# Two-layer decoder on one core: the narrow causal score blocks of the diagonal share PSUM banks

## The chip, the cores and the metric

One core of a Trainium2 chip runs the whole program. The metric is the device time of one execution in microseconds (us). The engines are TensorE (PE, with its weight loads as PEld), VectorE (DVE), ScalarE (ACT), GpSimd (POOL) and the DMA queues, here those that SyncE (SP) and POOL start.

## What is computed

Input is x, 4 sequences of 1024 tokens and 256 channels, and a context of 77 tokens. Two layers follow each other, and each adds three things to x, all behind a layer norm: a causal self attention with 16 heads of 16 channels, a cross attention on the context, and a gated feed-forward part with quantised values. Only the two self attentions are touched by the change:

```
att = (q k^T) / sqrt(D) + slope * (key - query)      # layer 0, key <= query only
y   = softmax(att) v                                 # layer 0
Z = 2*log(|q k^T| + 1e-7) + log(scale) + G[query] - G[key]   # layer 1, key <= query only
P = exp(Z - rowmax(Z));  y = (P v) / sum(P)          # layer 1; G is the cumulative log of a gate
```

In layer 1, exp of 2*log is a square, so the kernel takes the absolute value of the score, adds a small number and squares it, and multiplies the decay (G[query] - G[key]) in apart.

## The kernel before

The work of an attention is cut into 32 groups, numbered n: two layers, 4 sequences, 4 groups of 4 heads (`HG`). The scores of a group stand with 128 keys on the partitions and up to 512 queries along a PSUM bank. A group has two halves of 512 queries. In half 0 there are 4 key tiles `kt` (of 128 keys), in half 1 there are 8. A key tile below the diagonal meets all 512 queries. The last four of a half, here called the first to fourth diagonal tile, meet 512, 384, 256 and 128 of them (`key_span`), since a query sees no later key. So a head has one fill of a PSUM bank for each key tile, and its width is 512, 384, 256 or 128 columns.

**Layer 0** (step `exp`). PE fills a bank with scores (L850) and adds the causal mask in the first 128 columns of a diagonal tile (L853). ACT takes the exponential into an SBUF buffer `prob` (L1740). Step `pv` multiplies it with the values (L866), one step for the 4 heads of a key tile.

**Layer 1** (step `power`). PE fills a bank (L918). Odd heads are emptied by DVE (absolute value by a bit mask, L1346), even ones by ACT (L1774). ACT squares all of them in place (step `square`, L1779). For a diagonal tile POOL then multiplies the first 128 columns by a decay (L1985), whose factors `decays` are made by PE (L906, L909) and ACT (L1764) at the start of each half. Step `weigh` multiplies with the values: the blocks off the diagonal (L936) need the square, and the block on the diagonal (L945) needs POOL's product. After the last `weigh` of a half ACT copies the sums out (L1674) and PE turns them (L773).

**Order.** Every engine works through one list of steps in order (`schedule`, `walk`). In it the attention is merged with a second stream of the sequence before: cross attention and feed-forward part. The merge goes by costs written beside the steps: a fill costs 0.85 per column, and `pause` steps hold a place for time. The second stream begins each cross attention and each feed-forward part with a cost of 8000 (`START_COST`) for its layer norm, during which only attention steps are in the list. A bank is given to fills from a ring of 8 in the order in which they come free, so PE waits for the engine that empties the fill that had the bank before. `prob` has 12 buffers, used in turn.

Of the kernel before, what the change touches and what calls it, by code (L numbers as in the profile page):

```python
# [150 lines left out]

def exponentials_steps(n):
    for half in range(2):
        keys = (half + 1) * TPB
        for kt in range(keys):
            for h in range(HG):
                yield ("exp", n, half, kt, h), 0 if h == HG - 1 else 0.85 * key_span(half, kt)[1]
            if kt >= 2:
                yield ("pv", n, half, kt - 2), 0
            yield ("pause",), 0.85 * key_span(half, kt)[1]  # L160
        for kt in range(keys - 2, keys):
            yield ("pause",), 400
            yield ("pv", n, half, kt), 0
        yield ("out", n, half), 800
        yield ("normalise", n, half), 300


def powers_steps(n):
    for half in range(2):
        keys = (half + 1) * TPB  # L170
        yield ("v_decayed", n, half), 0
        for h in range(HG):
            yield ("diag_decay", n, half, h), 300
        last = None
        for kt in range(keys):
            for h in range(HG):
# [6 lines left out]
                yield ("pause",), 0.85 * key_span(half, kt)[1]  # L183
        yield ("square", n, half, *last), 0
        for kt in range(keys - 2, keys):
# [248 lines left out]

def emptied_by(step):

    if step[0] == "power":
        return "vector" if step[4] % 2 else "scalar"
# [3 lines left out]
class Places:  # L442
# [4 lines left out]
    def __init__(self, order):  # L447
# [35 lines left out]
        for step in order:  # L483
            if step[0] in ("pv", "weigh"):
                made_by = "exp" if step[0] == "pv" else "power"
                for h in range(HG):
                    self.user_of_prob[self.prob[(made_by, *step[1:], h)]] = self.result[step]
# [14 lines left out]
def build(nc, x, ctxt, w, consts, out):  # L502
# [4 lines left out]
    with ExitStack() as ctx:  # L507
# [149 lines left out]
        def group_done(n):  # L657
            return places.result[("pv" if n < BATCH * NG else "weigh", n, 1, NT - 1)]
# [98 lines left out]
        def diag_number(n, half, kt, h):  # L757

            return (n - BATCH * NG) * NT * HG + kt * HG + h + 1
# [8 lines left out]
        def tensor_program(e):  # L768
# [75 lines left out]
            def exp(n, half, kt, h):  # L844
                bank = bank_of("exp", n, half, kt, h)
                s = n % 2
                q0, width = key_span(half, kt)
                go.wait_ge(SQ_here[s], operands_here(n))
                go.wait_ge(*free("exp", n, half, kt, h))
                mm = e.matmul(bank[:, 0:width], SK[s][0:L0_ROWS, h, kt * P:(kt + 1) * P], SQ[s][0:L0_ROWS, h, q0:q0 + width],  # L850
                              start=True, stop=True)
                if q0 == kt * P:
                    mm = e.matmul(bank[:, 0:P], ident_bf[:, :], mask_kq[:, 0, :], start=False, stop=True,  # L853
                                  skip_group_check=True)
                mm.then_inc(results, 1)

            def pv(n, half, kt):
# [5 lines left out]
                for h in range(HG):  # L863
                    go.wait_ge(*empty("exp", n, half, kt, h))
                    pr = prob[places.prob["exp", n, half, kt, h] % NPROB]
                    mm = e.matmul(bank[h * STRIP:(h + 1) * STRIP, HALF - width:HALF],  # L866
                                  head_strip(V_all, kt, g * HG + h), pr[:, 0:width], start=kt == 0,
                                  stop=kt == (half + 1) * TPB - 1)
# [44 lines left out]
            def power(n, half, kt, h):  # L913
                bank = bank_of("power", n, half, kt, h)
                s = n % 2
                q0, width = key_span(half, kt)
                go.wait_ge(*free("power", n, half, kt, h))
                e.matmul(bank[:, 0:width], SK[s][0:L1_ROWS, h, kt * P:(kt + 1) * P], SQ[s][0:L1_ROWS, h, q0:q0 + width],  # L918
                         start=True, stop=True).then_inc(results, 1)

            def weigh(n, half, kt):
# [8 lines left out]
                probs = [prob[places.prob["power", n, half, kt, h] % NPROB] for h in range(HG)]  # L930
                for k in range(first, width // P):
                    t = q0 // P + k
                    for h in range(HG):
                        go.wait_ge(squared, nth["square", n, half, kt, h] + 1)
                        go.wait_ge(v_decayed, decayed_tiles(n, t))
                        mm = e.matmul(near[h * STRIP:(h + 1) * STRIP, c0 + k * P:c0 + (k + 1) * P],  # L936
                                      head_strip(V_decayed[t % TPB], kt, h), probs[h][:, k * P:(k + 1) * P],
                                      start=kt == 0 and k == first, stop=True, skip_group_check=True)
                if diag:
# [3 lines left out]
                    for h in range(HG):  # L943
                        go.wait_ge(diag_decayed, diag_number(n, half, kt, h))
                        mm = e.matmul(far[h * STRIP:(h + 1) * STRIP, c0:c0 + P], head_strip(V_all, kt, g * HG + h),  # L945
                                      probs[h][:, 0:P], start=True, stop=True)
# [209 lines left out]
        def vector_program(e):  # L1156
# [181 lines left out]
            def power(n, half, kt, h):  # L1338
                if h % 2 == 0:
                    return  # L1340
                number = places.prob["power", n, half, kt, h]
                bank = bank_of("power", n, half, kt, h)
                width = key_span(half, kt)[1]
                go.wait_ge(*full("power", n, half, kt, h))
                go.wait_ge(results, places.user_of_prob.get(number - NPROB, 0))
                e.tensor_scalar(prob[number % NPROB][:, 0:width].bitcast(I32), bank[:, 0:width].bitcast(I32), 0x7FFFFFFF,  # L1346
# [934 lines left out]
```

## Time and profile before

| | |
|---|---|
| median of 3 runs | 2924.71 us (2922.68 to 2928.16) |
| profiled execution | 2932.81 us |
| span of its records | 2931.5 us |
| PE / PEld busy | 2352.7 / 1369.7 us |
| DVE / ACT / POOL busy | 1935.4 / 1441.2 / 737.3 us |
| mean granted TensorE clock | 0.897 |

Busy time is time in which at least one instruction of the engine runs. The span ends with the last record; the profiled execution is 1.3 us longer than its span and 8.1 us longer than the median of the runs. The prediction works on the profiled execution and moves to the median at the end.

### The profile page before, as it was taken

Reading aid. Unit: us, or ns where it says so; the run is one execution under the profiler, and the core shown is the slowest. Engines: PE = TensorE matmul, PEld = TensorE weight load, DVE = VectorE, ACT = ScalarE, POOL = GpSimd, SP = SyncE. Lnnn points to the kernel's source line nnn. Section 1 sums busy time; section 2 is a strip of 40 time slices with the busy share of each in tenths; the row PEclk is TensorE's granted clock in tenths of the full one; section 3 lists DMA queues with packets and bytes.
Section 4 is the critical chain, followed back from the end, with each engine's and each line's share of the span. In section 5 each row is a group of like instructions: output and inputs, shape, how many; then the busy total and the mean of one; then the engine's idle time right before and its main releaser. Section 6 shows DMA issues by size and latency. Waiting matters only on the chain. (4 is left out here: it accounts for less than half of the span.)

```text
span 2931.5 us, 42556 instructions
## 1 busy us (share of the span) xinstructions
PE 2352.7 (80%) x15457; PEld 1369.7 (47%) x15518; DVE 1935.4 (66%) x4962; ACT 1441.2 (49%) x3177; POOL 737.3 (25%) x1088
## 2 busy tenths in 40 slices
PE   4897879877798777688879877887987698879767
PEld 2443435534455433344445444544555355546545
DVE  2754577677476788666856578666755676577567
ACT  2455434434434343344555566645854566657411
POOL 0010012100022002220024332444434344446323
PEclk8898889979899897899889889888999899989889
DMA  6344321112402112311211221121121221220000
GB/s 170 71 114 95 91 82 34 35 45 49 134 22 46 46 22 61 88 31 45 47 37 35 51 51 27 40 63 35 32 50 36 62 45 40 44 54 8 27 30 15
DMA packets 95374, 154.69 MB, mean 53 GB/s; under 512 B 12062, under 2 KB 79782, under 8 KB 88542
## 3 DMA queue, kind: packets, MB, share of 16 engines
q1 hardware_dynamic: 87358, 120.85, 18.2%
q0 software_dynamic: 7808, 31.13, 3.5%
q8 instruction: 123, 2.02, 0.3%
q14 instruction: 85, 0.70, 0.1%
HBM read 102.92 MB, written 49.02 MB: 52 GB/s over the span
## 5 line engine op out<-in xcount | busy, mean ns | idle before, releaser
L1740 ACT ACTIVATE prob<-bank 128x512 f32<-128x512 f32 (+3 forms) x768 | 344.3, 499 | 356.2 <-PE bank L853 179.8
L1779 ACT ACTIVATE prob<-prob 128x512 f32<-128x512 f32 (+3 forms) x768 | 369.2, 525 | 111.0 <-DVE prob L1346 109.4
L1291 DVE CUSTOM_DVE_ANT_0 bank<-bank,mask_qk 128x128 f32<-128x128 f32 (+3 forms) x512 | 245.4, 505 | 153.3 <-PE bank L834 152.3
L1985 POOL TENSOR_TENSOR prob<-prob,Y 128x128 f32<-128x128 f32 x512 | 241.6, 493 | 260.0 <-ACT prob L1779 258.5
L834 PE MATMUL bank<-SK,SQ 102*128 102x512 bf16 (+3 forms) x768 | 228.0, 358 | 89.7 <-issue 25.4
L850 PE MATMUL bank<-SQ,SK 105*128 105x512 bf16 (+3 forms) x768 | 245.3, 353 | 51.6 <-DMA SQ<-max_dram 13.2
L1038 PE MATMUL bank<-arena 128*128 128x385 f32 (+2 forms) x640 | 252.6, 522 | 31.0 <-DMA arena<-VO_dram 25.9
L1066 PE MATMUL bank<-arena 128*128 128x256 f32 (+1 forms) x960 | 258.1, 396 | 2.9 <-ACT arena L1867 2.9
L1346 DVE TENSOR_SCALAR prob<-bank 128x512 int32<-128x512 int32 (+3 forms) x384 | 201.7, 548 | 59.8 <-PE bank L918 58.5
L918 PE MATMUL bank<-SQ,SK 96*128 96x512 bf16 (+3 forms) x768 | 205.3, 345 | 40.6 <-DVE prob L1346 34.9
L1674 ACT ACTIVATE arena<-bank 128x256 f32<-128x256 f32 (+5 forms) x260 | 132.5, 513 | 186.6 <-PE bank L773 62.4
L773 PE MATMUL bank<-ident,arena 128*128 128x128 f32 (+4 forms) x772 | 134.6, 302 | 108.7 <-POOL arena L2030 39.9
L1066 PEld LDWEIGHTS bank<-arena 128*128 128x128 f32 (+1 forms) x960 | 181.9, 198 | 63.3 <-issue 29.1
L1774 ACT ACTIVATE prob<-bank 128x512 f32<-128x512 f32 (+3 forms) x384 | 187.9, 489 | 40.9 <-PE bank L918 40.8
L1121 PE MATMUL bank<-arena 128*128 128x352 f32 x512 | 183.4, 489 | 25.2 <-ACT arena L1674 20.1
L2030 POOL TENSOR_TENSOR arena<-arena 128x704 f32<-128x704 f32 (+1 forms) x92 | 109.1, 1186 | 373.8 <-DVE arena L1541 221.8
L2018 POOL TENSOR_TENSOR arena<-arena 128x616 f32<-128x616 f32 (+1 forms) x64 | 88.0, 1375 | 433.3 <-DVE arena L1450 433.3
L1295 DVE TENSOR_REDUCE row_max<-bank 128x1 f32<-128x512 f32 x256 | 175.7, 686 | 16.6 <-PE bank L834 16.4
L1436 DVE TENSOR_REDUCE arena<-bank 128x6 f32<-128x462 f32 (+1 forms) x160 | 85.9, 537 | 141.6 <-PE bank L1038 141.4
L834 PEld LDWEIGHTS bank<-SK,SQ 102*128 102x128 bf16 x768 | 73.8, 103 | 217.2 <-issue 60.7
L866 PE MATMUL bank<-prob,V 128*32 128x512 f32 (+3 forms) x1536 | 170.2, 529 | 0.6 <-DVE arena L1440 0.4
L773 PEld LDWEIGHTS bank<-ident,arena 128*128 128x128 f32 (+4 forms) x772 | 93.6, 150 | 163.2 <-DVE arena L1452 74.0
(206 smaller groups left out, 4508.2 us busy)
## 6 DMA issues: line engine op xcount, KB each, us to landing
qk_dram<-qk_parts SPq DMA_DIRECT2D x128, 192.0 KB, 2.8
SQ<-qk_dram SPq DMA_DIRECT2D x32, 384.0 KB
SK<-qk_dram SPq DMA_DIRECT2D x32, 384.0 KB
SQ<-qk_dram SPq DMA_DIRECT2D x32, 256.0 KB
SK<-qk_dram SPq DMA_DIRECT2D x32, 256.0 KB
A_dram<-arena SPq DMA_DIRECT2D x48, 154.0 KB
VO_dram<-arena SPq DMA_DIRECT2D x48, 154.0 KB
arena<-fp_gu_dram POOLq DMA_DIRECT2D x4, 1408.0 KB, 6.5
```

The costliest lines, as they stand in the source:

```text
L773: return e.transpose(bank[0:columns, at:at + rows], src, ident[0:rows, 0:rows])
L834: e.matmul(bank[:, 0:width], SQ[s][0:MAX_ROW, h, t * P:(t + 1) * P], SK[s][0:MAX_ROW, h, k0:k0 + width], start=True, stop=True).then_inc(r ...
L850: mm = e.matmul(bank[:, 0:width], SK[s][0:L0_ROWS, h, kt * P:(kt + 1) * P], SQ[s][0:L0_ROWS, h, q0:q0 + width], start=True, stop=True)
L918: e.matmul(bank[:, 0:width], SK[s][0:L1_ROWS, h, kt * P:(kt + 1) * P], SQ[s][0:L1_ROWS, h, q0:q0 + width], start=True, stop=True).then_inc ...
L1038: mm = e.matmul(bank[:, 0:n * M], xT[:, t % 2, c, :], A[:, c, h0 * M:(h0 + n) * M], start=c == 0, stop=c == CC - 1)
L1066: mm = e.matmul(bank[:, 0:C], pT[0:m, k, :], VO[0:m, k, :], start=k == 0, stop=k == nk - 1)
L1291: masked = e.tensor_tensor_reduce(bank[:, 0:width], bank[:, 0:width], mask_qk[:, HALF - width:HALF], 1.0, NEG, ALU.add, ALU.max, to)
L1346: e.tensor_scalar(prob[number % NPROB][:, 0:width].bitcast(I32), bank[:, 0:width].bitcast(I32), 0x7FFFFFFF, None, ALU.bitwise_and).then_in ...
L1740: e.activation(prob[number % NPROB][:, 0:width], bank[:, 0:width], ACT.Exp).then_inc(scalar_emptied, 1)
L1774: e.activation(prob[number % NPROB][:, 0:width], bank[:, 0:width], ACT.Abs).then_inc(scalar_emptied, 1)
L1779: e.activation(pr, pr, ACT.Square, bias=EPS_POW / 2, scale=0.5).then_inc(squared, 1)
L1985: e.tensor_tensor(pr[:, 0:P], pr[:, 0:P], decays[h][:, k * P:(k + 1) * P], ALU.mult).then_inc(diag_decayed, 1)
```

## The change

The widths 384 and 128 make 512, and so do 256 and 256. The changed kernel fills one bank with both. The bank of a head's second diagonal tile takes the same head's fourth tile in its last 128 columns. The bank of the third tile takes 256 columns of one head and 256 of the next. So a half has 10 diagonal fills in place of 16, all 512 wide, and ACT, DVE and POOL have one instruction for each of these. PE has the same matmuls as before, of the same widths. POOL's instruction covers two blocks of 128 columns for the two new kinds of fill. The fourth tile's `pv` or `weigh` now stands behind the second's, and the third tile's is the last of the half. In the diff, `d` is the first diagonal tile.

```diff
+def fills_of(half):
+    return [(i, h) for i in range(half * TPB + 2) for h in range(HG)] + [(half * TPB + 2, h) for h in range(0, HG, 2)]
+def pieces_of(half, i, h):
+    d = half * TPB
+    if i <= d:
+        return [(i, h, 0, HALF)]
+    if i == d + 1:
+        return [(d + 1, h, 0, 3 * P), (d + 3, h, 3 * P, P)]
+    return [(d + 2, h + j, j * 2 * P, 2 * P) for j in range(2)]
...
 def powers_steps(n):
...
-        for kt in range(keys):
-            for h in range(HG):
-                yield ("power", n, half, kt, h), 0
-                if last:
-                    yield ("square", n, half, *last), 0
-                last = (kt, h)
-                if h == HG - 1 and kt >= 2:
-                    yield ("weigh", n, half, kt - 2), 0
-                yield ("pause",), 0.85 * key_span(half, kt)[1]
-        yield ("square", n, half, *last), 0
-        for kt in range(keys - 2, keys):
+        before, last = None, half * TPB + 2
+        for i, h in fills_of(half):
+            yield ("power", n, half, i, h), 0
+            if before:
+                yield ("square", n, half, *before), 0
+            before = (i, h)
+            if h == (2 if i == last else HG - 1) and i >= 2:
+                for kt in key_tiles(half, i - 2):
+                    yield ("weigh", n, half, kt), 0
+            yield ("pause",), 0.85 * HALF
+        yield ("square", n, half, *before), 0
+        for i in range(last - 1, last + 1):
             yield ("pause",), 400
-            yield ("weigh", n, half, kt), 0
+            for kt in key_tiles(half, i):
+                yield ("weigh", n, half, kt), 0
...
+def squared_by_vector(half, i, h):
+    return h == 2 if i == half * TPB + 2 else h % 2 == 1
...
+            def power(n, half, i, h):          # tensor program; exp has the same loop
...
+                for kt, head, at, width in pieces_of(half, i, h):
+                    q0, _ = key_span(half, kt)
+                    mm = e.matmul(bank[:, at:at + width], SK[s][0:L1_ROWS, head, kt * P:(kt + 1) * P],
+                                  SQ[s][0:L1_ROWS, head, q0:q0 + width], start=True, stop=True)
+                mm.then_inc(results, 1)
...
-                e.activation(prob[number % NPROB][:, 0:width], bank[:, 0:width], ACT.Exp).then_inc(scalar_emptied, 1)
+                e.activation(prob[number % NPROB][:, :], bank[:, :], ACT.Exp).then_inc(scalar_emptied, 1)
...
+                if i == half * TPB:
+                    mine, factors = blocks[:, 0, :], decays[h][:, 0:P]
+                elif i == half * TPB + 1:
+                    mine, factors = blocks[:, 0:TPB:TPB - 1, :], decays[h].rearrange("p (a k) -> p a k", k=P)[:, 1:TPB:2, :]
+                else:
+                    go.wait_ge(*empty("diag_decay", n, half, h + 1))
+                    both = Y[:, 2 * h:2 * h + 4, :].rearrange("p a (c k) -> p (a c) k", k=P)
+                    mine, factors = blocks[:, 0:TPB:2, :], both[:, 2:2 * TPB:TPB, :]
...
-                e.tensor_tensor(pr[:, 0:P], pr[:, 0:P], decays[h][:, k * P:(k + 1) * P],
-                                ALU.mult).then_inc(diag_decayed, 1)
+                e.tensor_tensor(mine, mine, factors, ALU.mult).then_inc(diag_decayed, 1)
```

On PE, this is half 0 of the first group of the third sequence in layer 1, before the change (L918 are the scores, L936 and L945 the two kinds of product with the values, L773 on xn_b the start of the second stream's cross attention):

```order
L918 MATMUL bank<-SQ,SK 128x512 x4
L918 MATMUL bank<-SQ,SK 128x384 x4
L918 MATMUL bank<-SQ,SK 128x256 x4
L936 MATMUL bank<-prob,V_decayed 32x128 x12
L945 MATMUL bank<-prob,V 32x128 x4
L918 MATMUL bank<-SQ,SK 128x128 x4
L936 MATMUL bank<-prob,V_decayed 32x128 x8
L945 MATMUL bank<-prob,V 32x128 x4
L936 MATMUL bank<-prob,V_decayed 32x128 x4
L945 MATMUL bank<-prob,V 32x128 x8
L773 MATMUL bank<-ident,xn_b 128x128 x4
```

The same place on PE in the changed kernel, from the last of its four pairs of 384 and 128 on (scores are L968 there, the products L988 and L997, the transposes L820):

```order
L968 MATMUL bank<-SQ,SK 128x384
L968 MATMUL bank<-SQ,SK 128x128
L968 MATMUL bank<-SQ,SK 128x256 x4
L988 MATMUL bank<-prob,V_decayed 32x128 x12
L997 MATMUL bank<-prob,V 32x128 x4
L988 MATMUL bank<-prob,V_decayed 32x128 x8
L997 MATMUL bank<-prob,V 32x128 x8
L988 MATMUL bank<-prob,V_decayed 32x128 x4
L997 MATMUL bank<-prob,V 32x128 x4
L820 MATMUL bank<-ident,xn_b 128x128 x4
```

All score matmuls now stand ahead of the first product, and the third tile's products (the last L988 and L997) are the last.

On ACT, the end of the same half before the change (L1774 is the absolute value of a fill, L1779 the square, L1674 on outT the copy of the sums):

```order
L1774 ACTIVATE prob<-bank 128x256
L1779 ACTIVATE prob<-prob 128x256 x2
L1774 ACTIVATE prob<-bank 128x128
L1779 ACTIVATE prob<-prob 128x256
L1779 ACTIVATE prob<-prob 128x128
L1774 ACTIVATE prob<-bank 128x128
L1779 ACTIVATE prob<-prob 128x128 x3
L1674 ACTIVATE outT<-bank 128x384
```

And the end of it in the changed kernel (L1822, L1827 and L1724 in the same parts):

```order
L1822 ACTIVATE prob<-bank 128x512
L1827 ACTIVATE prob<-prob 128x512 x2
L1822 ACTIVATE prob<-bank 128x512
L1827 ACTIVATE prob<-prob 128x512 x3
L1724 ACTIVATE outT<-bank 128x384
```

In the whole half ACT has 5 absolute values and 10 squares in place of 8 and 16, and the last ones are 512 wide in place of 128.

## Rows read from the trace of the kernel before

**Rows 1.** Windows (layer 0's attention, layer 1's): PE, PEld, DVE, ACT, POOL busy; clock.

```profile
95.00:1450.00 1355.00, 1102.53 (x6098) 587.97 (x6117) 908.46 (x2567) 594.43 (x1277) 152.94 (x160) 0.89 0.25 60
1495.00:2745.00 1250.00, 1038.38 (x8495) 639.31 (x8534) 832.42 (x1911) 773.13 (x1749) 522.83 (x852) 0.91 0.18 41
```

**Rows 2.** Waits of PE in 1495 to 2745: us in total, times, longest.

```profile
PE bank L918 <- DVE prob L1346: 34.9, 12, 4.5
PE bank L802 <- DVE prob L1346: 23.4, 2, 11.7
...
PE bank L945 <- POOL prob L1985: 6.3, 12, 1.4
...
PE bank L936 <- ACT prob L1779: 3.3, 2, 2.9
```

**Rows 3.** The same for PEld, whose idle time also shows short stalls of PE.

```profile
PEld bank L945 <- POOL prob L1985: 23.8, 61, 1.6
PEld bank L936 <- ACT prob L1779: 22.4, 54, 3.2
```

**Rows 4.** PEld in layer 0, 95 to 1450: who waited for the exponential.

```profile
PEld bank L850 <- ACT prob L1740: 18.1, 23, 0.8
```

**Rows 5.** Groups by shape, ACT: busy us, mean ns, idle before.

```profile
L1779 ACT ACTIVATE prob<-prob 128x512 f32<-128x512 f32 x384 | 229.1, 632 | 58.6 <-DVE prob L1346 57.4
L1779 ACT ACTIVATE prob<-prob 128x384 f32<-128x384 f32 x128 | 65.2, 528 | 30.2 <-DVE prob L1346 29.9
L1779 ACT ACTIVATE prob<-prob 128x256 f32<-128x256 f32 x128 | 50.5, 417 | 16.7 <-DVE prob L1346 16.7
L1779 ACT ACTIVATE prob<-prob 128x128 f32<-128x128 f32 x128 | 33.6, 311 | 5.5 <-DVE prob L1346 5.4
L1774 ACT ACTIVATE prob<-bank 128x512 f32<-128x512 f32 x192 | 114.5, 597 | 21.2 <-PE bank L918 21.1
L1774 ACT ACTIVATE prob<-bank 128x128 f32<-128x128 f32 x64 | 17.6, 276 | 11.9 <-PE bank L918 11.9
L1740 ACT ACTIVATE prob<-bank 128x512 f32<-128x512 f32 x384 | 221.3, 599 | 259.9 <-PE bank L850 173.5 <-PE bank L853 83.9
L1740 ACT ACTIVATE prob<-bank 128x128 f32<-128x128 f32 x128 | 27.1, 289 | 24.9 <-PE bank L853 24.8
```

**Rows 6.** The same view, DVE's absolute value and POOL's products.

```profile
L1346 DVE TENSOR_SCALAR prob<-bank 128x512 int32<-128x512 int32 x192 | 127.7, 681 | 29.8 <-PE bank L918 29.4
L1346 DVE TENSOR_SCALAR prob<-bank 128x128 int32<-128x128 int32 x64 | 16.6, 284 | 16.5 <-PE bank L918 16.4
L1985 POOL TENSOR_TENSOR prob<-prob,Y 128x128 f32<-128x128 f32 x512 | 241.6, 493 | 260.0 <-ACT prob L1779 258.5
L2030 POOL TENSOR_TENSOR arena<-xn_b,arena 128x256 f32<-128x256 f32 x32 | 20.5, 639 | 53.0 <-DVE xn_b L1551 53.0
L2030 POOL TENSOR_TENSOR arena<-arena 128x704 f32<-128x704 f32 x68 | 94.3, 1386 | 213.4 <-DVE arena L1551 116.0 <-DVE arena L1541 90.9 <-DVE arena L1561 6.5
```

**Rows 7.** Timeline at the end of a half: start, us, what, [idle before].

```profile
2037.27 6.45 POOL L1985 TENSOR_TENSOR prob<-prob,Y 128x128 f32<-128x128 f32 x11
...
2038.49 0.39 PE L918 MATMUL bank<-SQ,SK 96*128 96x128 bf16 x4
...
2043.37 0.82 PE L945 MATMUL bank<-prob,V 128*32 128x128 f32 x4 [0.66 <-POOL prob L1985]
2044.12 1.13 PE L1141 MATMUL bank<-arena 128*128 128x256 f32 x4
```

**Rows 8.** Timeline of the half whose order stands above.

```profile
2157.52 0.99 PE L918 MATMUL bank<-SQ,SK 96*128 96x256 bf16 x3 [3.29 <-DVE prob L1346]
...
2169.05 2.31 PE L1038 MATMUL bank<-arena 128*128 128x308 f32 x4 [2.21 <-DMA arena<-VO_dram]
```

**Rows 9.** Chain that ended last: the same place in two successive sequences.

```profile
2154.75 14.16 DMA arena<-VO_dram
...
2485.71 14.48 DMA arena<-VO_dram
```

More of the change, by code:

```diff
@@ L432, in sums_ended @@
     return {"out": [("sum", *step[1:])], "out_both": [("near_sum", *step[1:]), ("far_sum", *step[1:])]}.get(step[0], [])
+def squared_by_vector(half, i, h):
+    return h == 2 if i == half * TPB + 2 else h % 2 == 1
 def emptied_by(step):
     if step[0] == "power":
-        return "vector" if step[4] % 2 else "scalar"
+        return "vector" if squared_by_vector(*step[2:]) else "scalar"
     return "scalar" if step[0] in EMPTIED_BY_ACT else "vector"
@@ L486, in __init__ @@
                 for h in range(HG):
-                    self.user_of_prob[self.prob[(made_by, *step[1:], h)]] = self.result[step]
+                    fill, _ = fill_of(*step[2:], h)
+                    self.user_of_prob[self.prob[(made_by, *step[1:3], *fill)]] = self.result[step]
 class Waits:
@@ L657, in group_done @@
         def group_done(n):
-            return places.result[("pv" if n < BATCH * NG else "weigh", n, 1, NT - 1)]
+            return places.result[("pv" if n < BATCH * NG else "weigh", n, 1, last_key_tile(1))]
         def front(l, b):
@@ L842, in max_rows_, with exp @@
                             ident_bf[:, :]).then_inc(results, 1)
-            def exp(n, half, kt, h):
-                bank = bank_of("exp", n, half, kt, h)
+            def exp(n, half, i, h):
+                bank = bank_of("exp", n, half, i, h)
                 s = n % 2
-                q0, width = key_span(half, kt)
                 go.wait_ge(SQ_here[s], operands_here(n))
[L849 to L854, printed above, removed]
+                go.wait_ge(*free("exp", n, half, i, h))
+                for kt, head, at, width in pieces_of(half, i, h):
+                    q0, _ = key_span(half, kt)
+                    mm = e.matmul(bank[:, at:at + width], SK[s][0:L0_ROWS, head, kt * P:(kt + 1) * P],
+                                  SQ[s][0:L0_ROWS, head, q0:q0 + width], start=True, stop=True)
+                    if q0 == kt * P:
+                        mm = e.matmul(bank[:, at:at + P], ident_bf[:, :], mask_kq[:, 0, :], start=False, stop=True,
+                                      skip_group_check=True)
                 mm.then_inc(results, 1)
@@ L911, in diag_decay @@
                 mm.then_inc(results, 1)
-            def power(n, half, kt, h):
-                bank = bank_of("power", n, half, kt, h)
+            def power(n, half, i, h):
+                bank = bank_of("power", n, half, i, h)
                 s = n % 2
[L916 to L919, printed above, removed]
+                go.wait_ge(*free("power", n, half, i, h))
+                for kt, head, at, width in pieces_of(half, i, h):
+                    q0, _ = key_span(half, kt)
+                    mm = e.matmul(bank[:, at:at + width], SK[s][0:L1_ROWS, head, kt * P:(kt + 1) * P],
+                                  SQ[s][0:L1_ROWS, head, q0:q0 + width], start=True, stop=True)
+                mm.then_inc(results, 1)
             def weigh(n, half, kt):
@@ L942, in weigh @@
                         go.wait_ge(*free("far_sum", n, half))
-                    for h in range(HG):
-                        go.wait_ge(diag_decayed, diag_number(n, half, kt, h))
+                    for h, (fill, at) in enumerate(fills):
+                        go.wait_ge(diag_decayed, diag_number(n, half, *fill))
                         mm = e.matmul(far[h * STRIP:(h + 1) * STRIP, c0:c0 + P], head_strip(V_all, kt, g * HG + h),
-                                      probs[h][:, 0:P], start=True, stop=True)
+                                      probs[h][:, at:at + P], start=True, stop=True)
                 mm.then_inc(results, 1)
@@ L1782, in out_both @@
                 c0 = 0 if half else P
-                go.wait_ge(results, places.result["weigh", n, half, (half + 1) * TPB - 1])
+                go.wait_ge(results, places.result["weigh", n, half, last_key_tile(half)])
                 if (n, half) == (BATCH * NG, 0):
@@ L1970, in v_decayed_ @@
                     if (n, half) != (BATCH * NG, 0):
-                        go.wait_ge(results, places.result["weigh", n + half - 1, 1 - half,
-                                                           (TPB if half else NT) - 1])
+                        go.wait_ge(results, places.result["weigh", n + half - 1, 1 - half, last_key_tile(1 - half)])
                     e.tensor_tensor(
```

113 lines of the change are left out of this document (62 added, 51 removed).

## The prediction, made before the changed kernel ran

> **What bounds the kernel now.** I read the windows first, one for each attention [rows 1]. In layer 0's attention PE is busy 1102.5 of 1355 us (81%), in layer 1's 1038.4 of 1250 us (83%). ACT, which the change relieves most, is busy 594 us (44%) and 773 us (62%). So PE, with its in-order list, is nearest to a bound, and its matmuls are the same before and after. What can be won are waits of PE, and in layer 1 there are 212 us in which PE stands still.
>
> The waits of PE in that window say for whom [rows 2]. The largest is L918, a score matmul that wants a bank which DVE's L1346 has not emptied: 34.9 us in 12 waits. It is not L1346 that is slow: at 2157.52 PE stands for 3.29 us [rows 8] while DVE works through a layer norm of the second stream that stands ahead of the absolute values in its list. The 23.4 us at L802 are two waits of 11.7 us of the gate's matmul behind a long chain of small DVE operations. Both are head-of-line waits on DVE and not counts of narrow blocks. The waits of the products on their own chain are L945 on POOL, 6.3 us, and L936 on the square, 3.3 us [rows 2].
>
> That view counts a matmul as busy until its modelled end, so short stalls vanish in it. PEld shows them: its loads for L945 stood 23.8 us behind POOL (61 times), those for L936 22.4 us behind ACT's square (54 times) [rows 3]. Together this is 46.2 us, over the 32 halves of layer 1 1.44 us each. The timeline shows one such end: the last narrow scores at 2038.49, and the last products at 2043.37 after several waits, since POOL has 11 products of 0.59 us in a row, 6.45 us [rows 7]. In layer 0 the same kind of stall is small: 18.1 us of PEld at L850 on the exponential [rows 4], in 23 waits, none of which shows as idle time of PE.
>
> **What the change removes, step by step.** It takes away instructions, not elements, so I price the fixed part of each.
>
> *Squares.* 384 narrow ones are busy 65.2 + 50.5 + 33.6 = 149.3 us; 192 of 512 columns at 229.1/384 = 0.597 us are 114.5 us [rows 5]. ACT saves 34.8 us.
>
> *Absolute values on ACT.* Busy 114.5/192 = 0.596 us at 512 columns and 17.6/64 = 0.275 us at 128 [rows 5]. A third of the difference, 0.107 us, is 128 columns, so 0.168 us is fixed. 96 fewer: 16.1 us.
>
> *Absolute values on DVE.* 0.665 and 0.259 us [rows 6], fixed part 0.124 us, 96 fewer: 11.9 us.
>
> *Exponentials.* 221.3/384 = 0.576 us and 27.1/128 = 0.212 us [rows 5], fixed part 0.090 us, 192 fewer: 17.3 us of ACT in layer 0.
>
> *POOL's products.* 512 at 0.472 us (241.6 us) become 128 of these and 192 on two blocks of 128 columns. The trace has no such two-block form. Its bounds are 0.64 us, the 256-wide L2030, and twice the single one, 0.944 us [rows 6]. The slope from 256 to 704 columns, (1.387 - 0.641)/448, gives 0.213 us for 128 columns more, so 0.685 us. I take 0.66 us, near the 256-wide row: 60.4 + 126.7 = 187 us, 54 us saved, and nothing saved at the upper bound. The Trainium skill (GPSIMD Engine Reference, section on elementwise cycle accounting) puts a two-input operation at about 2.6 cycles per element, by its own 1.2 GHz 0.28 us for 128 more, which is an estimate of 0.75 us for the pair and 37 us saved; the trace's slope is flatter.
>
> So in layer 1 ACT loses 50.9 us of 773, 1.6 us a half, and DVE 12 of 832. These are no gains yet.
>
> **What lies on the path.** Three kinds of place.
>
> (a) *The halves in which attention runs alone*, at the 8 starts of a cross attention or feed-forward part in layer 1. At the four feed-forward starts nothing else is in PE's list, and right behind the products it goes on at 2044.12 [rows 7]. There 11 products of POOL become about 6, 6.45 us become 4.0 us, and ACT is 1.6 us shorter. I take 2.0 us each, 8 us. At the four cross starts the saving is eaten: after the half PE stands until 2169.05 for the cross attention's weights [rows 8], and they arrive no sooner. 0 us. The wait of 3.29 us ahead of it stays as well, since the ring of banks comes round at the eighth fill either way and the DVE frees it at the same time.
>
> (b) *The other 24 halves.* The stall at the end of a half is a backlog: 4 narrow fills are planned at 4 x 109 units of the list's cost, and a sequence takes 2485.71 - 2154.75 = 331 us [rows 9] for the attention stream's 120,700 units (front 23,900, values 6,800, four groups of 22,500), so 2.74 ns a unit. The fourth tile's 435 units are 1.19 us, while ACT needs 4 x 0.262 + 2 x 0.275 = 1.6 us and POOL 4 x 0.472 = 1.9 us for it. After the change each 512-wide fill has 435 units, 1.19 us, against 0.9 us of ACT and 0.66 us of POOL, and no backlog builds. Against that stands a longer last chain. Before: 0.284 + 0.311 + 0.493 = 1.09 us from the last scores through absolute value, square and product. After: 0.681 + 0.632 + 0.66 = 1.97 us, 0.88 us more. But the last fill now stands 435 - 109 = 326 units earlier against the last products, 0.89 us, so the two cancel and the backlog's part is the gain. Of 1.44 us a half I take a third, 0.5 us, 12 us in all; the ends are 0 and 1.44 us.
>
> (c) *Layer 0.* No product is behind the square there and PE does not idle for ACT. 2 us, with 0 and 17 us as ends.
>
> Given back: about 6 us, a quarter, where PE then meets the other stream's chains, which set most of the waits not named above. 8 + 12 + 2 - 6 = 16 us. The profiled execution of 2932.8 us becomes 2916.8 us; it is 8.1 us above the median of the runs, so I forecast **2909 us**, 0.55% faster.
>
> **What stays at nothing.** The score matmuls: same count and widths. The reader of a shared bank now waits for both of its matmuls; four narrow ones take 0.39 us together [rows 7], so the first block is ready about 0.1 us later, under ACT's own queue. The Trainium skill (PSUM, Partial Sum Buffer, rules on bank collisions) says that a bank is to be guarded as a whole and not by address, so the first block can't be read early; by that alone every merged fill would start 0.1 us later, 384 x 0.1 = 38 us of lateness if nothing covered it. Here 8 banks in the ring cover it. The wait of ACT at the next half's decays is for the same last product of POOL as before. DMA queues are not touched.
>
> **Rivals.**
>
> *B, the whole stall goes.* If backlog is all of it, the 46.2 us [rows 3] vanish but for the four cross starts (4 x 1.44 = 6 us): 40 us, 2893 us profiled, 2885 us. For it: 61 of the stalls are on POOL, which loses a quarter of its products' time. Against: some stalls are in the middle of a half, where nothing changes but the queue.
>
> *C, hidden.* PE's time is its own work plus DVE's head-of-line waits (58 us, [rows 2]), and what ACT saves goes into ACT's idle time: 2925 us, give or take 5. For it: idle PE names the products for only 9.6 us. Against: PEld, and the four waits in a row on POOL [rows 7].
>
> *D, slower: the last wide fill is late.* The place is the third tile's product, last in PE's list. Its chain is 0.88 us longer, and the 0.89 us of cover exist only if the second stream's steps fall into the 326 units. Those steps are lumps (560 to 1200 units), and `pause` holds no engine. If none falls there in the 24 halves, 24 x 0.88 = 21 us are added, less the 8 us of (a): 13 us, 2938 us. It decides once the last products wait over 1.44 us a half. Against it: before the change the end of a half was not at its chain of 1.09 us but at a backlog behind it, as POOL's 11 products show.
>
> **How the numbers follow.** Chances: as forecast (A) 0.50, B 0.12, C 0.23, D 0.15. A alone spans 2900 to 2919. From B's edge to D's: 2884 to 2934 us leaves out the outer half of B and the outer third of D. A measurement tells 0.2%, 5.8 us, from no change, that is below 2919 or above 2930.5. Faster: 0.47 of A, 0.12 of B, 0.05 of C, 0.64. Slower: 0.13 of D and 0.02 of C, 0.15. Same: the rest, 0.21.
>
> **What would show it.** In the new trace: 576 exponentials, 384 + 192 squares all 512 wide (576), POOL's 320 products, the paired ones at 0.64 to 0.69 us; ACT's busy time down by some 68 us, POOL's by 54 us. PEld's waits of the products on POOL and on the square together at about 30 us in place of 46. PE's waits on L1346 and at the gate unchanged within a few us. No POOL run of over 4.5 us at a feed-forward start. I would be wrong if the paired product costs near 0.94 us, if the last products of a half wait longer than before (D), or if the changed merge moves the gate's matmuls or the layer norms to places where PE has less in hand, which none of these rows can show; each such wait is worth up to 11.7 us [rows 2].

## The result, and the profile after

The changed kernel takes **2890.39 us** (median of 4 runs, 2886.59 to 2896.58) against 2926.43 us before (4 runs, 2922.68 to 2936.07). The ratio is 0.988, with 95% interval 0.986 to 0.9899. So it is 36 us faster, where 16 us were forecast. The profiled execution took 2891.56 us (span 2890.3). The one of before took 2932.81 us and was 8 us above its median, so the two profiles differ by 41 us, some 8 us of which is not the change. That part lies ahead of layer 1: in e1 and e9 below, whose layer 0 is as before, the first half of layer 1 also ends 8.2 and 10.0 us earlier than in the profile of before.

The changed kernel's engines over the span (busy us, share, instructions), and behind them the two windows that answer to [rows 1], with the same columns:

```profile
PE 2325.6 (80%) x15518; PEld 1364.8 (47%) x15518; DVE 1931.8 (67%) x4866; ACT 1397.5 (48%) x2697; POOL 705.4 (24%) x896
```

```profile
95.00:1450.00 1355.00, 1100.03 (x6157) 596.49 (x6156) 915.12 (x2588) 581.63 (x1090) 153.16 (x160) 0.89 0.25 60
1495.00:2745.00 1250.00, 1042.44 (x8592) 647.42 (x8589) 847.34 (x1867) 747.14 (x1467) 497.96 (x668) 0.91 0.18 41
```

In layer 1's window ACT fell by 26 us and POOL by 25 us, less than by the instructions that went, since more of the work now fits into the same 1250 us. Cut to the attention of layer 1 itself, it is

```profile
1488.00:2706.00 1218.00, 1020.91 (x8533) 631.35 (x8531) 829.18 (x1817) 745.44 (x1461) 490.68 (x660) 0.92 0.19 42
```

that is 1218 us where it was 1250, with PE busy 84% of it in place of 83%. PE has the same matmuls in both, and yet only 14.5 of these 32 us are idle time that went (211.6 to 197.1 us); 17.5 us went out of its busy time, in which short stalls do not show. The groups by shape that answer to [rows 5] and [rows 6]:

```profile
L1827 ACT ACTIVATE prob<-prob 128x512 f32<-128x512 f32 x576 | 341.3, 631 | 110.9 <-DVE prob L1397 109.5
L1789 ACT ACTIVATE prob<-bank 128x512 f32<-128x512 f32 x576 | 326.7, 600 | 334.8 <-PE bank L898 176.6 <-PE bank L901 155.9
L1822 ACT ACTIVATE prob<-bank 128x512 f32<-128x512 f32 x288 | 172.0, 597 | 35.3 <-PE bank L968 35.2
L1397 DVE TENSOR_SCALAR prob<-bank 128x512 int32<-128x512 int32 x288 | 191.5, 681 | 48.6 <-PE bank L968 48.4
...
L2039 POOL TENSOR_TENSOR prob<-prob,Y 128x256 f32<-128x256 f32 x192 | 147.4, 787 | 73.9 <-ACT prob L1827 72.4
L2039 POOL TENSOR_TENSOR prob<-prob,Y 128x128 f32<-128x128 f32 x128 | 61.6, 486 | 194.9 <-ACT prob L1827 193.8
```

All counts are as the diff says. The product over two blocks is busy 147.4/192 = 0.768 us (mean 0.787), so POOL's products fell from 241.6 to 209.0 us, 33 us. The squares are one group of 341.3 us where four added up to 378.4 us [rows 5].

PE's waits in the window 1488 to 2706, the same columns as [rows 2]:

```profile
PE bank L968 <- DVE prob L1397: 29.0, 9, 4.5
PE bank L820 <- DVE prob L1397: 19.8, 2, 9.9
PE bank L997 <- POOL prob L2039: 13.5, 23, 3.0
PE bank L988 <- ACT prob L1827: 8.3, 12, 2.4
```

PEld's, which answer to [rows 3]:

```profile
PEld bank L968 <- DVE prob L1397: 36.3, 20, 4.7
PEld bank L988 <- ACT prob L1827: 26.2, 51, 2.7
PEld bank L997 <- POOL prob L2039: 23.1, 33, 3.2
PEld bank L968 <- ACT prob L1822: 5.6, 16, 1.0
```

And the rows of before that answer to the first and the last of these, which the prediction had not looked at:

```profile
PEld bank L918 <- DVE prob L1346: 46.2, 37, 4.7
PEld bank L918 <- ACT prob L1774: 8.2, 23, 1.0
```

This is the surprise of the trace. The products' own waits, which the prediction meant to shorten, are not shorter: 23.8 + 22.4 = 46.2 us before [rows 3], 23.1 + 26.2 = 49.3 us now. They are fewer and longer. What did get shorter is the score matmuls' wait for a *bank*: 46.2 + 8.2 = 54.4 us in 60 waits became 36.3 + 5.6 = 41.9 us in 36.

Two places in the timeline. First the end of a half shown in [rows 7]:

```profile
2018.74 4.05 POOL L2039 TENSOR_TENSOR prob<-prob,Y 128x256 f32<-128x256 f32 x5
...
2022.85 0.41 PE L997 MATMUL bank<-prob,V 128*32 128x128 f32 x4 [0.55 <-POOL prob L2039]
2023.19 1.13 PE L1193 MATMUL bank<-arena 128*128 128x256 f32 x4
```

POOL's last run is 4.05 us, five products of two blocks, in place of 6.45 us for 11 of one block. The prediction calls this place the start of a feed-forward part, and it is none. In the trace of before, products of that feed-forward part (L1121) run from the half before this one on, and one stands between the last scores of this very half:

```profile
1968.03 2.53 PE L1121 MATMUL bank<-arena 128*128 128x352 f32 x8
...
2037.21 1.45 PE L1121 MATMUL bank<-arena 128*128 128x352 f32 x4
```

In the list of either kernel the four feed-forward parts that begin beside layer 1's attention do so in the middle of a second half, and no half ends while the attention stands alone there.

Second the start of a cross attention, as in [rows 8]:

```profile
2135.21 0.61 PE L968 MATMUL bank<-SQ,SK 96*128 96x256 bf16 x2 [3.18 <-DVE prob L1397]
...
2146.19 1.28 PE L1090 MATMUL bank<-arena 128*128 128x308 f32 x4 [2.56 <-DMA arena<-VO_dram]
```

The wait behind DVE's layer norm is there again, 3.18 us for 3.29, and PE again stands until the weights have come. The chain of before had these transfers 331 us apart [rows 9]. Now it is 2446.27 - 2132.45 = 313.8 us:

```profile
2132.45 13.61 DMA arena<-VO_dram
...
2446.27 14.14 DMA arena<-VO_dram
```

**Where the time left.** I took the end of each of the 32 halves of layer 1 (ACT's copy of the sums) in both traces. The first half's copy in each:

```profile
1506.56 0.98 ACT L1674 ACTIVATE outT<-bank 128x384 f32<-128x384 f32 x2 [1.77 <-PE bank L945]
```

```profile
1499.48 0.59 ACT L1724 ACTIVATE outT<-bank 128x512 f32<-128x512 f32 x1
```

The first half ends at 1507.54 and 1500.07 (-7.5 us, the part that is not the change), the last at 2744.49 and 2705.83 (-38.7). Of the 31.2 us between, the four halves at the place of [rows 7] (the third group's first half of each sequence) give 1.6, 1.3, 3.0 and -1.6, together 4.3 us; the cross starts give 1.6 us; all others 25 us. The four halves in which a feed-forward part really starts are among the others, with 0.8, 2.7, 4.3 and 0.5 us. The last sequence, beside which no next one is projected, gives nothing: at the end of the half before it the difference is already -39.4 us.

### The profile page after: what moved, and what is told of

Its sections match the earlier page's. It is cut to its first block and busy times, and to the rows that moved or that the text cites. A ratio compares the mean times of both kernels' runs of the same rounds, so it can differ in the third digit from the quotient of the medians.

```text
span 2890.3 us, 41795 instructions
## 1 busy us (share of the span) xinstructions
PE 2325.6 (80%) x15518; PEld 1364.8 (47%) x15518; DVE 1931.8 (67%) x4866; ACT 1397.5 (48%) x2697; POOL 705.4 (24%) x896
## 5 line engine op out<-in xcount | busy, mean ns | idle before, releaser
L1789 ACT ACTIVATE prob<-bank 128x512 f32<-128x512 f32 x576 | 326.7, 600 | 334.8 <-PE bank L898 176.6
L1827 ACT ACTIVATE prob<-prob 128x512 f32<-128x512 f32 x576 | 341.3, 631 | 110.9 <-DVE prob L1397 109.5
L881 PE MATMUL bank<-SK,SQ 102*128 102x512 bf16 (+3 forms) x768 | 227.8, 358 | 97.2 <-DMA SK<-const_ones_rows 38.7
L898 PE MATMUL bank<-SQ,SK 105*128 105x512 bf16 (+3 forms) x768 | 238.8, 354 | 50.5 <-DMA SQ<-max_dram 15.0
L2039 POOL TENSOR_TENSOR prob<-prob,Y 128x256 f32<-128x256 f32 (+1 forms) x320 | 208.8, 666 | 268.9 <-ACT prob L1827 266.2
L820 PE MATMUL bank<-ident,arena 128*128 128x128 f32 (+4 forms) x772 | 132.4, 300 | 126.4 <-POOL arena L2083 41.7
L1397 DVE TENSOR_SCALAR prob<-bank 128x512 int32<-128x512 int32 x288 | 191.5, 681 | 48.6 <-PE bank L968 48.4
L1724 ACT ACTIVATE arena<-bank 128x256 f32<-128x256 f32 (+5 forms) x260 | 132.1, 511 | 189.0 <-PE bank L820 65.9
L968 PE MATMUL bank<-SQ,SK 96*128 96x512 bf16 (+3 forms) x768 | 194.1, 343 | 32.2 <-DVE prob L1397 29.0
L1822 ACT ACTIVATE prob<-bank 128x512 f32<-128x512 f32 x288 | 172.0, 597 | 35.3 <-PE bank L968 35.2
L1347 DVE TENSOR_REDUCE row_max<-bank 128x1 f32<-128x512 f32 x256 | 175.5, 685 | 17.5 <-PE bank L881 17.3
L820 PEld LDWEIGHTS bank<-ident,arena 128*128 128x128 f32 (+4 forms) x772 | 92.8, 149 | 177.5 <-DVE arena L1502 70.0
L1090 PEld LDWEIGHTS bank<-arena 128*128 128x128 f32 x640 | 122.3, 206 | 95.8 <-issue 60.3
```

Source lines behind the costliest of these rows:

```text
L820: return e.transpose(bank[0:columns, at:at + rows], src, ident[0:rows, 0:rows])
L881: e.matmul(bank[:, 0:width], SQ[s][0:MAX_ROW, h, t * P:(t + 1) * P], SK[s][0:MAX_ROW, h, k0:k0 + width], start=True, stop=True).then_inc(r ...
L898: mm = e.matmul(bank[:, at:at + width], SK[s][0:L0_ROWS, head, kt * P:(kt + 1) * P], SQ[s][0:L0_ROWS, head, q0:q0 + width], start=True, st ...
L968: mm = e.matmul(bank[:, at:at + width], SK[s][0:L1_ROWS, head, kt * P:(kt + 1) * P], SQ[s][0:L1_ROWS, head, q0:q0 + width], start=True, st ...
L1090: mm = e.matmul(bank[:, 0:n * M], xT[:, t % 2, c, :], A[:, c, h0 * M:(h0 + n) * M], start=c == 0, stop=c == CC - 1)
L1397: e.tensor_scalar(prob[number % NPROB][:, :].bitcast(I32), bank[:, :].bitcast(I32), 0x7FFFFFFF, None, ALU.bitwise_and).then_inc(vector_emp ...
```

## The experiments

Each kernel was timed beside the kernel before, and its ratio is to the runs of before of the same session (medians 2924 to 2927 us). The 95% intervals reach 4 to 9 us to either side, and differences between two runs carry at least that much noise.

**e1, layer 1 alone.** Layer 0 goes back to a bank for each narrow block.

```
 def exponentials_steps(n):
-        for i, h in fills_of(half):
-            yield ("exp", n, half, i, h), 0
+        for kt in range(keys):
+            for h in range(HG):
+                yield ("exp", n, half, kt, h), 0 if h == HG - 1 else 0.85 * key_span(half, kt)[1]
```

> Only layer 1 shares banks; layer 0 is as before. Landmarks of the two traces put 6.6 us of the gain before 1491 us and 32 us behind it. If the two parts add up, the ratio to the kernel before is 0.989 to 0.991 (about 29 us). If layer 0's share was chance and not its merged exponentials, it is 0.988, as with both.

Measured 2896.41 us, ratio 0.9904 (0.9887 to 0.9922), as expected. So layer 1 has some 30 of the 36 us. The 6 us that are left for layer 0 are not clear of noise: the intervals overlap, and the profiles of e1 and of the changed kernel reach the end of layer 1's last half at the same time, 2705.78 and 2705.83 us. Term (c) was 2 us, and nothing here contradicts it.

**e2, e3, e4: the instructions narrow again, banks and order as changed.** In e2 ACT goes over a shared bank in two instructions (384 + 128 or 256 + 256 columns), in e3 POOL takes its two blocks in two, in e4 ACT, DVE and POOL all do. This parts what fewer instructions bring from what the banks and the order do.

```
-                e.activation(prob[number % NPROB][:, :], bank[:, :], ACT.Abs).then_inc(scalar_emptied, 1)
+                for _, _, at, width in pieces_of(half, i, h):
+                    done = e.activation(prob[number % NPROB][:, at:at + width], bank[:, at:at + width], ACT.Abs)
+                done.then_inc(scalar_emptied, 1)
```
```
-                e.tensor_tensor(mine, mine, factors, ALU.mult).then_inc(diag_decayed, 1)
+                    for a in range(2):
+                        done = e.tensor_tensor(mine[:, a, :], mine[:, a, :], factors[:, a, :], ALU.mult)
```

> Banks, matmuls and the order of the list as in the changed kernel, but ACT works each bank off in two instructions again (384 + 128, 256 + 256), for the exponential, the absolute value and the square. Theory F (the gain is the fixed part of ACT's instructions): most of the gain goes, ratio 0.996 to 1.000. Theory R (the gain is in PE's list: fewer fills for the ring of 8 banks, scores side by side): it stays, ratio 0.988 to 0.990.

> As the changed kernel, but POOL's product of two blocks is two products of one block again, so POOL has 512 of 0.49 us and not 128 + 192 of 0.79 us: 33 us of POOL more. If POOL's saving has a part in the gain, ratio 0.990 to 0.993. If it has none, 0.988.

> As the changed kernel, but ACT, DVE and POOL all have their narrow instructions back; what is left of the change is the shared bank and the order of the list. Theory F: 0.999 to 1.003, nothing left. Theory R: 0.988 to 0.991. Something between names the shares.

Measured: e2 2901.34 us, 0.9918 (0.9899 to 0.9936); e3 2907.58 us, 0.9939 (0.9925 to 0.9953); e4 2912.74 us, 0.9953 (0.9936 to 0.997). So ACT's share is 11 us, POOL's 17 us, and all together 22 us. e2 and e4 lie between the ranges of the two theories, and e3 lost a little more than expected. That the whole is less than the sum would fit two delays on the same chain, but 6 us are within the noise. And a kernel that has not one instruction less than before is still 0.47% faster. PEld's waits of e3 and of e4:

```profile
PEld bank L997 <- POOL prob L2043: 36.0, 46, 3.2
PEld bank L968 <- DVE prob L1397: 34.6, 18, 4.7
PEld bank L988 <- ACT prob L1827: 25.8, 53, 2.6
```

```profile
PEld bank L968 <- DVE prob L1398: 36.9, 21, 4.7
PEld bank L997 <- POOL prob L2051: 35.6, 45, 3.5
PEld bank L988 <- ACT prob L1834: 28.3, 52, 3.0
PEld bank L968 <- ACT prob L1827: 5.6, 16, 1.0
```

With narrow instructions the new order has 35.6 + 28.3 = 63.9 us of product waits, not 46.2: the new order with its shared banks makes them worse (its wide fill comes last), and the merged instructions bring them back to 49.3 us. The waits for banks are 42.5 us as in the changed kernel, so it is not the instructions that shortened these.

**e5, the same order without the sharing.** On top of e4, the second part of a shared fill gets a PSUM bank of its own. A half then uses 16 banks for its diagonal as before, while the order of the list and the `prob` buffers stay as changed. From e4 it differs only in banks. Both banks of a pair are held until both parts have been read, while the kernel before gave each back by itself.

```
             fills = kind in FILLS_A_BANK and not (kind in ("x_out", "f_down") and step[-1])
-            for fill in [step] if fills else sums_begun(step):
+            twin = [(*step, "second")] if kind in ("exp", "power") and step[3] > step[2] * TPB else []
+            for fill in [step] + twin if fills else sums_begun(step):
...
+                    if at:
+                        go.wait_ge(*free("power", n, half, i, h, "second"))
+                        bank = bank_of("power", n, half, i, h, "second")
```

> The list and the prob buffers of the changed kernel, with the narrow instructions of ACT, DVE and POOL (as e4_split_all, 0.9953), but the second part of a shared fill gets a PSUM bank of its own, so a half takes 16 banks from the ring again. What is left of the change is the order alone. Theory ring (fewer banks let PE run further ahead while DVE is busy): 0.999 to 1.001. Theory order (all scores ahead of the products, the fourth tile's work inside the second's place): still 0.995 to 0.996.

Measured 2929.78 us, ratio 1.0022 (1.0008 to 1.0035), a little above the range of theory ring. So the new order costs 0.2%, together with what goes with it in e5: fewer `prob` buffers taken (10 in place of 16 for the diagonal of a half) and pairs of banks held together. Sharing the banks, at the same instructions and the same order, is worth 17 us (2929.78 to 2912.74; by the ratios 0.7%). PEld's waits of e5:

```profile
PEld bank L978 <- DVE prob L1409: 48.0, 35, 4.7
PEld bank L1007 <- POOL prob L2064: 33.9, 38, 4.9
PEld bank L998 <- ACT prob L1847: 17.4, 45, 2.4
PEld bank L978 <- ACT prob L1840: 13.2, 25, 1.0
```

The waits for banks are 48.0 + 13.2 = 61.2 us against 42.5 us in e4. The products' waits moved the other way, 33.9 + 17.4 = 51.3 us against 63.9 us, so the waits name the bank as what changed but do not add up to the time. From the end of layer 1's first half to the end of its last one the profiles have 1237.0 us before, 1237.6 us in e5, 1226.7 us in e4 and 1205.8 us in the changed kernel. In layer 1 the order then costs about nothing, the shared banks bring 11 us and the fewer instructions 21 us. The other 8 us between the profiles of e5 and e4 stand ahead of layer 1, where the profiles of e9, e1 and before also lie 10 us apart with the same layer 0, so where they come from is not shown.

The lists of the kernels say why a shared bank helps. Each score fill of layer 1 takes over the bank of an earlier fill. Between the two stand on average 1583 columns of other scores in the kernel before, 1815 in the changed kernel and in e4, and 1512 in e5. That is the work with which PE can cover a late engine. As e5 has less of it than the kernel before, its 17 us rather overstate what the sharing brings.

**e10, a bank less.** The same question from the other side: the changed kernel with a ring of 7 banks.

```
-RING = 8
+RING = 7
```

> The changed kernel with 7 banks in the ring in place of 8, nothing else. e5 says that 16 banks a half in place of 10 cost 20 us. If that is the ring coming round, one bank less costs 5 to 25 us as well: ratio to before 0.990 to 0.997. If e5's cost had another cause (waits of its second matmul), 0.988 to 0.989.

Measured 2923.06 us, ratio 0.9991 (0.9977 to 1.0005), more than expected. One bank of eight is worth 33 us, nearly all that the change brought. But 25 us of them are lost before layer 1's first half ends, in layer 0, where PEld waits for a bank that DVE's row maximum still has; layer 1's attention itself has 6 us of them. So the run shows a tight ring, above all where the change gains little. The rows are of the changed kernel and of e10, 95 to 1450:

```profile
PEld bank L881 <- DVE row_max L1343: 33.8, 40, 5.1
```

```profile
PEld bank L881 <- DVE row_max L1343: 54.2, 69, 5.3
```

**e6, the last product off POOL's queue.** The third tile's product, last of a half, goes to DVE as a step of its own, `late`.

```
+            if i == last - 1:
+                for h in range(0, HG, 2):
+                    yield ("late", n, half, h), 0
```

> The changed kernel, but the decay products of the third tile, the last of each half, are made by DVE just ahead of the products that need them. POOL loses 64 instructions of 0.79 us (50 us), the last chain becomes shorter by about 0.4 us. Theory P (POOL's queue at the end of a half holds PE): faster than the changed kernel by 5 to 20 us, ratio to before 0.981 to 0.986. Rival: DVE, which is busy 67% and in order, waits for the squares and holds the second stream up: 0.989 to 0.994.

Measured 2897.23 us, ratio 0.9899 (0.988 to 0.9917). Its rows (PEld's waits, and DVE's new group):

```profile
PEld bank L1004 <- POOL prob L2053: 13.3, 17, 3.2
PEld bank L1004 <- DVE prob L1413: 8.5, 22, 1.2
```

```profile
L1413 DVE TENSOR_TENSOR prob<-prob,Y 128x256 f32<-128x256 f32 x64 | 32.5, 541 | 12.4 <-ACT prob L1845 12.3
```

The wait on POOL went from 23.1 to 13.3 us, but 8.5 us came on DVE, which also has 32.5 us more to do. Nothing is won, as the rival said.

**e7, e8, e12: later products, or the second stream ahead.** In e7 the places for the last two kinds of product are lengthened. This also makes the attention's steps cost more in sum than the total that the merge is told (`POWERS`), so the second stream comes earlier against them. e8 raises the total as well, so that only the products move. e12 lowers the total alone, to 20400, so that only the second stream moves. The diff is that of e8; e7 has its first part alone.

```
         for i in range(last - 1, last + 1):
-            yield ("pause",), 400
+            yield ("pause",), 1000
...
-FRONT0, FRONT1, VALUES, MAXIMA, EXPS, OUT, POWERS = 18800, 23900, 6800, 10400, 19500, 8000, 22500
+FRONT0, FRONT1, VALUES, MAXIMA, EXPS, OUT, POWERS = 18800, 23900, 6800, 10400, 19500, 8000, 24900
```

> The changed kernel with the two places for time ahead of the last products of a half in layer 1 at 1000 units and not 400, so that more of the second stream stands ahead of them. If PE stands for the last chain at the end of a half, ratio to before 0.983 to 0.987, below the changed kernel's 0.988. If those waits only move to the steps behind them, 0.988 to 0.990.

> As e7_late_products (0.979), but the total cost of a group of layer 1 is set from 22500 to 24900 units, as the longer places make it, so that the two streams end together again. If e7's gain is the work placed ahead of the last products, ratio 0.977 to 0.981. If it came from the second stream running ahead by a tenth, 0.986 to 0.990.

> The changed kernel with its places for time back at 400 units, but the total cost of a group of layer 1 put down as 20400 and not 22500, while its steps add up to 22464. So the second stream runs ahead of the attention by a tenth, as in e7_late_products (24864 against 22500), without longer places. If running ahead is what e7 gained by, ratio 0.978 to 0.982. If it takes both, 0.984 to 0.989.

Measured: e7 **2865.61 us**, 0.9793 (0.9774 to 0.9812), the best of all and 25 us under the changed kernel; e8 2895.78 us, 0.9897 (0.9875 to 0.9919); e12 2878.88 us, 0.9835 (0.9806 to 0.9863). PEld's waits of e8 and then of e7:

```profile
PEld bank L968 <- DVE prob L1397: 34.6, 18, 4.7
PEld bank L988 <- ACT prob L1827: 25.1, 60, 0.9
PEld bank L997 <- POOL prob L2039: 7.1, 14, 1.4
```

```profile
PEld bank L988 <- ACT prob L1827: 23.3, 49, 0.9
PEld bank L997 <- POOL prob L2039: 10.4, 19, 2.3
PEld bank L968 <- DVE prob L1397: 7.2, 16, 2.8
```

e7 came out below both of its ranges, e8 in that of the second stream, e12 just below that of "both". In e8 the products' waits fall from 49.3 to 32.2 us, and the time does not: these 17 us of waits were worth nothing when removed by order alone. In e7 and e12 the score fills' wait on DVE's L1397 goes from 36.3 to 7.2 and 13.0 us. Part of it moves to other instructions of DVE: over all of them it goes from 41.9 to 27.3 and 28.4 us. In the list the second stream's layer norms now stand elsewhere against the scores, which would explain it; the norms were not moved by themselves. In e7 the halves at the cross starts are 11.2, 12.0 and 17.8 us shorter than in the kernel before, and in e9, which shares no bank, 11.1, 10.6 and 16.5 us.

**e9, e11.** e9 is the kernel before with e7's longer places (the same edit of the pause). e11 is e8 with the same for layer 0's attention (`EXPS` 21900).

> The kernel before, nothing shared, with the same longer places (1000 units). If the end of a half was held in the kernel before by the same waits, it gains as much as the changed one does, some 25 us: ratio 0.989 to 0.993, and the sharing of banks is then worth its 1.2% apart from it. If longer places cover the backlog of narrow instructions as well, which is what the change removes, it gains more: 0.982 to 0.987.

> e8_late_balanced with 1000 units also ahead of the last products of layer 0, its group total from 19500 to 21900. Layer 0 has no chain behind the exponential: 0 to 5 us off e8, ratio 0.976 to 0.981.

Measured: e9 2886.79 us, 0.9864 (0.9841 to 0.9887); e11 2881.39 us, 0.9855 (0.9826 to 0.9885). e9 came out in the range of the higher gain. e11 was expected within 5 us of e8 and missed. The longer places bring the kernel before 38 us and the changed one 25 us. So the two gains overlap in part, and with both the change is still worth 21 us (2886.79 to 2865.61). e11 takes 14 us from e8 by layer 0; by what wait was not looked for.

## Why the prediction was right in sign and wrong in size

**The step that failed** is the one priced at nothing: "The wait of 3.29 us ahead of it stays as well, since the ring of banks comes round at the eighth fill either way", and, among the things to be seen, "PE's waits on L1346 ... unchanged". At the one place quoted it held (3.18 us). As a rule for the kernel it was wrong: over layer 1 the waits for a bank fell from 54.4 to 41.9 us by PEld, and by PE's own rows the wait on this instruction from 34.9 to 29.0 us. A half used 16 banks for its diagonal and now uses 10, so the fill that must wait for a late DVE or ACT instruction is one that lies more scores further on. e5 against e4 puts 17 us on this, 11 us of them seen inside layer 1. About the eighth fill is indeed the one that waits either way, but eight narrow fills are less work for PE than eight wide ones: on average 1583 columns before and 1815 now. The wait itself was the largest entry of [rows 2].

**Term (b), 0.5 us a half, 12 us.** The halves besides the two kinds of (a) gave 25 us in the profile, which includes the banks. Its argument fell too: the product waits were to go from 46 to about 30 us and are 49.3 us. The new order with its shared banks first raised them to 63.9 us (e4), so the prediction's cancelling of 0.88 us against 0.89 us was too kind to the longer last chain; fewer instructions then took 15 us of them back. As time, the fewer instructions are worth 22 us (e4 to the changed kernel), more than the 16 us forecast for everything.

**Term (a)** was 2.0 us at each of four feed-forward starts, 8 us. It was read at the wrong place: [rows 7] stands a half behind a start, and at the starts themselves no half ends, so the stall that was priced is not there. The four halves like [rows 7] gave 4.3 us. The halves that do hold a start gave 8.2 us; that this is near 8 is luck. The cross starts were forecast at 0 and gave 1.6 us. **Term (c)**, 2 us, lies between 0 and 6 us by e1. **Given back**, 6 us: I had put it down to PE meeting the other stream's chains once it is early. The only cost that the runs show is that of the new order with what goes with it, about 6 us by the ratio of e5.

**The two-block product** was taken at 0.66 us and is 0.768 us; POOL saved 33 us and not 54. The slope of the trace from 256 to 704 columns, of another form on other tiles, was a poor guide. The 0.75 us that was estimated from the Trainium skill (GPSIMD Engine Reference, section on elementwise cycle accounting) lay nearer. ACT's busy time fell by 1441.2 - 1397.5 = 43.7 us and not 68. The groups came out as priced: the squares have 37 us less (34.8 forecast), the exponentials 18 us (17.3), the absolute values 16 us (16.1). But instructions that stand back to back overlap in the record, and the engine's busy time counts an overlap once. In the trace of before a square of 0.63 us starts at 2085.51, and the next instruction starts 0.09 us before it ends:

```profile
2085.51 0.63 ACT L1779 ACTIVATE prob<-prob 128x512 f32<-128x512 f32 x1
2086.05 0.58 ACT L1774 ACTIVATE prob<-bank 128x512 f32<-128x512 f32 x1
```

So less goes out of the engine's time than out of its groups.

**The shared bank read as a whole.** That a merged fill can be read only when both its matmuls are done, 0.1 us later by the prediction, holds in e5 as well as in e4, for in both PE signals once, behind the second matmul. So no pair of runs prices it. e5 holds this lateness together with the cost of the new order and is 5 us slower than before (0.2%); the 38 us that the prediction worked out for the case of no cover did not come. The rule of the Trainium skill (PSUM, Partial Sum Buffer, on bank collisions) is to guard a bank as a whole. No run here reads a bank early, so the rule itself was not tried.

**The rivals.** B (2885 us) is nearest in time, but by another way than it said: the products' stalls did not vanish. That the range reached down to the measured time was owed to B, so it was luck. C, hidden, is refuted by e4 to the changed kernel. D named a real effect, as e5's 1.0022 and the 63.9 us of e4 show, and it was outweighed.

**What stays open.** How the 22 us of the merged instructions divide over places was not parted further than ACT and POOL. The waits that can be named do not account for the gain: in layer 1 those for banks fell by 12.5 us and the products' rose by 3 us, while the time fell by 31 us. What the fewer `prob` buffers bring was not parted from the order. And e7 and e12 say that where a layer norm falls against the scores is worth 12 to 25 us more; why a tenth ahead is the right amount was not tried beyond these two values.

## What to carry to other kernels

When narrow results are put together in one PSUM bank, count what it does to the ring of banks and not only the instructions that go: here the same columns in 10 fills rather than 16 gave 17 us, and the fewer instructions 22 us. Before pricing an unchanged wait at nothing, ask how many units of work lie between the fill that waits and the one it waits for. And a kernel that has a change in only one of these (narrow instructions in shared banks, or the same order in own banks) tells in one run which of the two pays.

## What the hardware showed that I had not expected

- POOL's product over two blocks of 128 columns: 0.768 us busy against 0.472 to 0.481 us for one block. So the second block costs 0.29 us, which leaves an estimate of 0.19 us as the fixed part of an instruction.
- A multiplication of the same 128 x 256 form takes DVE 0.541 us (e6), POOL 0.787 us (both means of one).
- One PSUM bank of eight in the ring is worth 33 us of 2890 us, 1.1% (e10), 25 us of them ahead of layer 1.
- Waits of PE's weight loads do not add up to time. From e5 to e4 those for banks fall by 19 us and the products' rise by 13 us, and layer 1 is 11 us shorter. In e8 the products' waits fall by 17 us, and the time stays.
